# Scan stage: three VectorE sums become accumulating transfers within SBUF

**Profiler page.** The page is one execution under the profiler, slowest core; times in us unless marked ns, Lnnn a source line. Parts: engine busy times, 40 slices in busy tenths (PEclk is TensorE's granted clock), DMA queues, the critical chain, the costliest instruction groups (busy, mean ns, idle before and its releaser), DMA issues. The chain is left out here.

```text
span 13370.7 us, 227528 instructions
## 1 busy us (share of the span) xinstructions
PE 10073.0 (75%) x79508; PEld 7480.1 (56%) x79508; DVE 10838.4 (81%) x22723; ACT 9336.7 (70%) x21751; POOL 4891.2 (37%) x4455
## 2 busy tenths in 40 slices
PE   7888888888888886777777777777777776455544
PEld 5666666666676665555555555555555554123343
DVE  6777777777777773599999999999999999999910
ACT  6888888888888885566767667666666666467710
POOL 4444454444444442112112112112112112178856
PEclk9999999999999997777777777777777777677755
DMA  3333333333333332111121121111211211076544
GB/s 71 79 84 88 84 79 79 80 87 88 79 79 79 84 86 69 32 53 52 48 56 50 49 56 49 52 53 48 56 50 48 57 45 38 17 139 123 105 79 69
DMA packets 1599947, 907.59 MB, mean 68 GB/s; under 512 B 60693, under 2 KB 1537368, under 8 KB 1598820
## 3 DMA queue, kind: packets, MB, share of 16 engines
q1 hardware_dynamic: 1345060, 756.57, 23.7%
q10 hardware_dynamic: 207104, 102.79, 2.7%
q0 software_dynamic: 46656, 33.68, 2.0%
HBM read 567.56 MB, written 325.32 MB: 67 GB/s over the span
## 5 line engine op out<-in xcount | busy, mean ns | idle before, releaser
L1237 PEld LDWEIGHTS s_pW<-s_XU,s_vh 128*128 128x128 f32 x6272 | 1416.1, 261 | 1969.7 <-ACT s_XU L1108 1699.7
L1237 PE MATMUL s_pW<-s_XU,s_vh 128*128 128x64 f32 x6272 | 1492.9, 331 | 1071.6 <-ACT s_XU L1108 1071.6
L1108 ACT ACTIVATE s_XU<-s_pW,s_zb 128x64 f32<-128x64 f32 x3136 | 992.5, 316 | 1790.1 <-PE s_pW L1237 1739.5
L833 POOL TENSOR_TENSOR s_rst<-s_var,s_epst 128x16 f32<-128x16 f32 (+1 forms) x100 | 141.7, 1417 | 3907.2 <-DVE s_var L80 3907.2
L1266 PE MATMUL s_pG<-s_wg,s_XNT 128*128 128x384 f32 (+1 forms) x3200 | 1507.3, 560 | 37.6 <-ACT s_Z L1087 37.6
L409 ACT ACTIVATE KB<-pV,qkb 32x392 f32<-32x392 f32 x2048 | 1189.6, 581 | 25.9 <-PE pV L499 1.9
L249 POOL TENSOR_TENSOR SS<-SS,mx 128x784 f32<-128x784 f32 x512 | 769.5, 1503 | 805.0 <-DVE mx L342 804.8
L1204 PEld LDWEIGHTS s_pY<-s_hident,s_XU 128*128 128x128 f32 (+1 forms) x3200 | 751.7, 305 | 177.7 <-issue 129.5
L257 POOL TENSOR_TENSOR XR<-XR,pbias 112x512 f32<-112x512 f32 x448 | 571.8, 1276 | 648.7 <-DMA XR<-in_x_dram 648.7
L461 ACT ACTIVATE XH<-XR,nm,rs 112x128 f32<-112x128 f32 x1792 | 731.3, 482 | 90.4 <-POOL nm L268 81.8
L507 PE MATMUL pS<-KB,QT 128*64 128x196 f32 x8192 | 793.2, 336 | 0.0
(11 more groups left out here) (262 smaller groups left out, 29675.0 us busy)
## 6 DMA issues: line engine op xcount, KB each, us to landing
XL<-in_x_dram SPq DMA_DIRECT2D x64, 1568.0 KB, 12.4
XR<-in_x_dram SPq DMA_DIRECT2D x64, 1568.0 KB, 18.0
x_dram<-XR SPq DMA_DIRECT2D x64, 1568.0 KB, 8.1
xh_dram<-XH SPq DMA_DIRECT2D x64, 1568.0 KB, 8.1
e_X<-out_dram SPq DMA_DIRECT2D x64, 1568.0 KB, 15.0
s_XQ<-xh_dram ACTq DMA_DIRECT2D x384, 256.0 KB, 2.8
out_dram<-s_IN SPq DMA_DIRECT2D x96, 1024.0 KB, 5.9
e_W<-in_w_dram SPq DMA_DIRECT2D x128, 256.0 KB, 3.2
```

Of the source, the lines that this page charges most:

```text
L1108: act.activation(XU[j % 2][:, t, :], pW[t // R % 2][:, B * (t % R):B * (t % R) + B], ACT.Tanh, bias=zb[:, 0:1], scale=0.5).then_inc(u_sb, 1)
L1237: pe.matmul(pW[t // R % 2][:, B * (t % R):B * (t % R) + B], vh[:], before, start=False, stop=True, skip_group_check=True).then_inc(z_ps, 1)
```

**Starting point.**

| what | value |
|---|---|
| time, median of 3 runs (13394.42 to 13395.24) | 13394.81 us |
| the profiled execution: its own time, its span | 13372.47 us, 13370.7 us |
| busy over the span: PE, PEld, DVE, ACT, POOL | 75%, 56%, 81%, 70%, 37% |
| busy from 6000 to 11000 us (scan stage): PE, DVE, ACT, POOL | 3738, 4752, 3436, 885 us |
| granted TensorE clock in that stretch | 0.75 |
| DMA share of the 16 engines in that stretch | 0.19 |
| residual on ScalarE, copy of 128x512 (L1078) | 0.58 us |
| as large, Identity with a bias (L1143) | 0.69 us |

**Reference program.**

```python
x = x + attention(layer_norm(x))                 # layer 0, windows of 7 x 7
t = x.reshape(64, 3136, 128)
t = t + recurrent_ffn(layer_norm(t))             # step by step over the tokens
x = t.reshape(64, 56, 56, 128)
x = x + gated_scan(layer_norm(x), Wf, Wi, Wd, A, B)   # layer 1: A and B are complex spectra
t = x.reshape(64, 3136, 128)
x = t + experts(layer_norm(t))                   # 8 of the tokens for each expert
```

**Modification.** Three VectorE operations leave the group: the sum of the B product's two parts (BX + Dl), the sum of the scan's two halves, and the sum with the residual. GpSimd issues three transfers from SBUF to SBUF in their place that add to what stands at the destination: Dl onto BX, the state XN onto X2, and the input term Wv onto X2. The residual's own buffer X2 is then stored instead of IN, and is loaded again once the store has landed. The last two products write XN and Wv in the layout of the residual, each in two halves; the factor 0.5 on the state's sum moves into ScalarE's copy of the residual as a bias of 0.5. Waits go over from VectorE's counts to the landing of the transfers. Its core (semaphores declared: `first_added`, `both_added`):

```diff
@@ -780,3 +780,3 @@
                 c, s = divmod(o, NO)
-                wait(sp, dv, (o - NX + 1) * NV)
+                wait(sp, x3_st, (o - NX + 1) * 16)
                 sp.dma_start(X2[o % NX][0:size(c)], tokens(x1_d, OS * s, OS, c)).then_inc(x2_ld[o % NX], 16)
@@ -793,6 +793,4 @@
                     c, s_ = divmod(o, NO)
-                    sp.wait_ge(dv, o * NV + NV)
-                    sp.dma_start(tokens(x3_d, OS * s_, OS, c),
-                                 IN[0:size(c)].rearrange("t r b c -> t (r b c)").rearrange("t (b c) -> t b c", b=OS)
-                                 ).then_inc(x3_st, 16)
+                    sp.wait_ge(both_added, (o + 1) * 16)
+                    sp.dma_start(tokens(x3_d, OS * s_, OS, c), X2[o % NX][0:size(c)]).then_inc(x3_st, 16)
             sp.wait_ge(x3_st, NGR * 16)
@@ -815,3 +813,21 @@
+            def add_state(o):
+                n = size(o // NO)
+                pool.wait_ge(dv, o * NV + NV - 2)
+                pool.dma_start(X2[o % NX][0:n].rearrange("t b c -> t (b c)"), XN[0:n].rearrange("t b c -> t (b c)"),
+                               accum_op=ALU.add).then_inc(first_added, 16)
+            def add_input(o):
+                n = size(o // NO)
+                pool.wait_ge(dv, o * NV + NV)
+                pool.wait_ge(first_added, (o + 1) * 16)
+                pool.dma_start(X2[o % NX][0:n].rearrange("t b c -> t (b c)"),
+                               Wv[0:n].rearrange("t r b c -> t (r b c)"),
+                               accum_op=ALU.add).then_inc(both_added, 16)
             for j, s, oc, o, scan, prep in slots():
+                if o is not None and o >= 1:
+                    add_input(o - 1)
                 if scan and s == NO - 2:
@@ -819,3 +835,3 @@
                     pool.wait_ge(raw_d, j + 1)
-                    wait(pool, bx_d, (j - 1) * NO)
+                    wait(pool, bp, (j - 1) * NO)
                     pb = par_b[j % 2][0:tj]
@@ -842,2 +858,10 @@
                     pool.tensor_tensor(sa[0:tj], sa[0:tj], phalf[0:tj], ALU.pow).then_inc(mag_d, 1)
+                if oc is not None:
+                    tc = size(oc // NO)
+                    pool.wait_ge(bp, oc + 1)
+                    pool.dma_start(BX[0:tc].rearrange("t r b c -> t (r b c)"), Dl[0:tc].rearrange("t r b c -> t (r b c)"),
+                                   accum_op=ALU.add).then_inc(bx_d, 16)
+                if o is not None:
+                    add_state(o)
+            add_input(NGR - 1)
@@ -899,3 +923,3 @@
-            def turned_by(tc, out, of, coef, part_sem, sem_, n):
+            def turned_by(tc, out, of, coef, part_sem):
@@ -907,4 +931,2 @@
                 dve.tensor_tensor(Dl[0:tc], of[:, ::-1], by(C), ALU.mult).then_inc(part_sem, 1)
-                dve.wait_ge(part_sem, n + 1)
-                dve.tensor_tensor(flat(out[0:tc]), flat(out[0:tc]), flat(Dl[0:tc]), ALU.add).then_inc(sem_, 1)
@@ -980,2 +1002,5 @@
+                    def grouped(v):
+                        return flat(v).rearrange("t (b c) -> t b c", b=OS)
                     def both(v):
@@ -997,5 +1022,4 @@
                     after(6)
-                    dve.wait_ge(bx_d, o + 1)
+                    dve.wait_ge(bx_d, (o + 1) * 16)
                     wait(dve, wv_d, o)
-                    wait(dve, x3_st, o * 16)
                     did(dve.tensor_tensor(flat(inp), flat(dl), flat(bx), ALU.mult))
@@ -1005,3 +1029,6 @@
                     after(7)
-                    turned_by(tm, Wv, inp, a, wp_d, wv_d, o)
+                    wait(dve, both_added, o * 16)
+                    turned_by(tm, Wv, inp, a, wp_d)
+                    dve.wait_ge(wp_d, o + 1)
+                    dve.tensor_tensor(flat(wv), flat(wv), flat(dl), ALU.add).then_inc(wv_d, 1)
                     dve.wait_ge(am, o * NA + 3)
@@ -1015,3 +1042,3 @@
                         dve.wait_ge(pb_d, j)
-                    turned_by(tc, BX, XN[0:tc].rearrange("t b (r c) -> t r b c", r=2), par_b[oc // NO % 2], bp, bx_d, oc)
+                    turned_by(tc, BX, XN[0:tc].rearrange("t b (r c) -> t r b c", r=2), par_b[oc // NO % 2], bp)
                 if o is not None:
@@ -1021,2 +1048,4 @@
                         dve.wait_ge(n_ps, oc * NQ + NQ)
+                        dve.wait_ge(bp, oc + 1)
+                    wait(dve, first_added, o * 16)
                     did(dve.scalar_tensor_tensor(f1[:, 1], t1, -1.0, d1, ALU.add, ALU.mult))
@@ -1038,10 +1067,9 @@
                     after(20)
-                    did(dve.scalar_tensor_tensor(rows(wv), both(f0[:, 0]), 1.0, rows(wv), ALU.add, ALU.mult))
-                    did(dve.scalar_tensor_tensor(rows(inp), both(f0[:, 1]), 1.0, rows(inp), ALU.add, ALU.mult))
+                    for r in range(2):
+                        did(dve.scalar_tensor_tensor(XN[0:tm, :, HC * r:HC * r + HC], f0[:, 0], 1.0, wv[:, r],
+                                                     ALU.add, ALU.mult))
                     after(22)
-                    did(dve.scalar_tensor_tensor(flat(wv), flat(wv), 0.5, flat(inp), ALU.add, ALU.add))
-                    after(23)
-                    did(dve.tensor_tensor(flat(inp).rearrange("t (b r c) -> t b r c", b=OS, r=2),
-                                          X2[o % NX][0:tm].rearrange("t b (r c) -> t b r c", r=2),
-                                          wv.rearrange("t r b c -> t b r c"), ALU.add))
+                    for r in range(2):
+                        did(dve.scalar_tensor_tensor(grouped(wv)[:, :, HC * r:HC * r + HC], f0[:, 1], 1.0, inp[:, r],
+                                                     ALU.add, ALU.mult))
                 if scan and s == NO - 2:
@@ -1077,3 +1105,4 @@
                 act.wait_ge(y_ps, oc * NQ + q + 1)
-                act.copy(X2[oc % NX][0:tc, Q * q:Q * q + Q, :].rearrange("t b c -> t (b c)"), pY[0:tc, :]).then_inc(x2_d, 1)
+                act.activation(X2[oc % NX][0:tc, Q * q:Q * q + Q, :].rearrange("t b c -> t (b c)"), pY[0:tc, :], ACT.Identity,
+                               bias=cols[0:tc, 1:2]).then_inc(x2_d, 1)
@@ -1119,4 +1148,4 @@
                             act.wait_ge(rs_d, oc + 1)
-                            wait(act, dv, (oc - 1) * NV)
-                            wait(act, bx_d, oc)
+                            wait(act, first_added, (oc - 1) * 16)
+                            wait(act, bp, oc)
                             wait(act, n_ps, oc * NQ)
@@ -1152,3 +1181,4 @@
                         if conv:
-                            act.wait_ge(bx_d, oc + 1)
+                            act.wait_ge(bp, oc + 1)
+                        wait(act, first_added, o * 16)
                         act.activation(f1[:, 0], t1, ACT.Square, bias=cols[0:tm, 2:3]).then_inc(am, 1)
@@ -1163,3 +1193,3 @@
                     act.wait_ge(g_sb, oc * OS + OS)
-                    act.wait_ge(bx_d, oc + 1)
+                    act.wait_ge(bx_d, (oc + 1) * 16)
                     act.activation(Dl[0:tc], Z[0:tc], ACT.Exp).then_inc(sp_d, 1)
```

More of the change, by code:

```diff
@@ L720, in scan_phase @@
         x2_ld = [sem(f"x2_ld{i}") for i in range(NX)]
-        x3_st = sem("x3_st")
+        x3_st = sem("x3_st"); first_added = sem("first_added"); both_added = sem("both_added")
         d_ld = sem("d_ld"); d_ps = sem("d_ps")
```

**Outcome.** The edit hardly moved the run time (-0.3%).

The changed kernel takes 13347.25 us (median of 6 runs, 13336.03 to 13381.59) against 13392.88 (6 runs, 13384.38 to 13395.24): ratio 0.997, 95% interval 0.9957 to 0.9983, so 46 us or 0.3% faster. The forecast was 13,280 us, 115 us faster. The profiled execution of the changed kernel is the slowest of its runs (13381.59 us, span 13379.6); that of the kernel before (13372.47 us) is faster than any of that kernel's six runs.

A forecast was written before the change was run, and what follows sets the result against it. ScalarE and TensorE were taken to set the recurrence's pace, VectorE only the last groups. Terms of -142 (wait), -20 (last groups) and +42 (bias) summed to -120 us; predicted 13,280 us, range 13,190 to 13,430.

The forecast's parts named there:

- VectorE's saving: Scan stage: VectorE loses about 6.6 us a group, some 650 us over 100 groups, most of it off the path.
- main term: One group in four: ScalarE's 5.9 us wait for GpSimd comes back, as VectorE reaches late statistics 6.6 us earlier; 142 us.
- The bias in the residual's copy: ScalarE's path, four copies a group: each grows from 0.58 to 0.69 us, costing 42 us.
- The end of the stage: Last groups, no recurrence beside them, bound by VectorE: five times about 5 us, less a longer tail, 20 us gained.
- The transfers: Adding transfers within SBUF: about 8.3 us for 1 MB; up to about 12.7 us each fits in ScalarE's pace.
- the way to slower: Accumulation taking 16 us from issue to landing: group about 67 us, time 13,880 us; chance of slower 0.24.

**Why the prediction promised too much.**

The prediction was 13,280 us; measured were 13347.25 us after 13392.88. The direction was right, the sum was not (its terms make 120 us, the time stated 115, measured were 46), and its terms missed in different ways. Times of a stretch are differences between the starts of ScalarE's exponentials, one to a group.

The main cause: VectorE's saving of 6.5 us a group reaches the end only in the last eight groups, which run beside half a recurrence or none: 242.5 us for four became 217.3, and 239.1 became 212.6, 52 us together. In the 22 chunks beside a full recurrence it bought nothing (5482.4 us before, 5495 and 5509 in two profiles after). Put back alone, one of the three VectorE sums (2.29 us) lengthened the last eight groups by 18.5 us, 2.3 each, and the full chunks not at all (5485.4 us).

The forecast's main term was that one wait in each chunk would vanish: ScalarE waited 5.9 us there for GpSimd, which had waited for VectorE's statistics, and VectorE would now reach these 6.6 us earlier, 142 us in all. This step failed. The statistics of a chunk's first group need the residual that ScalarE itself writes in step 4 of that slot. Before, they began only 2.5 us after that copy had ended (start us, duration; ScalarE, VectorE, GpSimd and ScalarE again, with the idle time before it in brackets):

```profile
7946.31 0.58 ACT L1078 COPY s_X<-s_pY 128x512 f32<-128x512 f32 x1
...
7949.37 3.18 DVE L915 BATCH_NORM_STATS2 s_st<-s_X 128x6 f32<-128x128 f32 x16
...
7953.55 2.20 POOL L833 TENSOR_TENSOR s_rst<-s_var,s_epst 128x16 f32<-128x16 f32 x1 [63.73 <-DVE s_var L80]
7955.83 4.84 POOL L835 TENSOR_TENSOR s_rst<-s_rst,s_nhalf 128x16 f32<-128x16 f32 x1
7960.74 0.69 POOL L837 TENSOR_TENSOR s_nmr<-s_mean,s_rst 128x16 f32<-128x16 f32 x1
...
7961.47 1.65 ACT L1124 ACTIVATE s_f<-s_X,s_nmr,s_rst 128x128 f32<-128x128 f32 x4 [5.95 <-POOL s_nmr L837]
```

The changed kernel at the same place:

```profile
7968.76 0.68 ACT L1106 ACTIVATE s_X<-s_pY,s_cols 128x512 f32<-128x512 f32 x1
...
7969.48 3.19 DVE L937 BATCH_NORM_STATS2 s_st<-s_X 128x6 f32<-128x128 f32 x16 [2.31 <-ACT s_X L1106]
...
7981.58 1.66 ACT L1153 ACTIVATE s_f<-s_X,s_nmr,s_rst 128x128 f32<-128x128 f32 x4 [3.51 <-POOL s_nmr L853]
```

VectorE now stands 2.31 us in front of the statistics. From the copy's end to the normalised tokens the loop through VectorE and GpSimd takes 12.1 us (7981.58 - 7969.44), and ScalarE reaches that point on its own 3.5 us earlier. However early VectorE is, 3.5 to 3.8 us of the wait stay. The trace of before had it: of the 5.9 us at most 2.5 could go, 60 us over 24 chunks, not 142.

Even the 2.3 us that did go (54 us in 24 waits) are missing from the full chunks. The bias in the residual's copy, charged with 42 us, explains little of this: with the plain copy back the 22 chunks took 5482.2 us, 13 less than in the nearer profile, while two profiles of the unaltered changed kernel are 14 us apart. ScalarE's 0.1 us a copy mostly became a longer wait for TensorE (1158.9 instead of 1132.1 us in a stretch of 4000 us with 256 copies).

The rest went, as far as these runs tell, to TensorE. With GpSimd's power replaced by a product the wait fell by another 1.3 us, and the same chunk still took 249.17 us: the first slot lost 1.7 us, the third gained 1.4, with as many products but a granted clock of 0.73 for 0.78. And with TensorE kept busy, by six products a slot that nobody reads, in the pause that ScalarE's exponentials leave it, the changed kernel's 22 full chunks became 20 us shorter than those of the kernel before treated alike (5462.0 against 5482.5), where without the products they are 13 to 27 us longer. So in the changed kernel TensorE's clock has a part in holding the chunk. In the kernel before, the time did not move with these products, at a clock of 0.81 instead of 0.75; ScalarE only waited longer for the path through VectorE, 7.3 us instead of 5.9. This does not clear the clock there, since its lower level returns at the same places in 18 of the 22 full chunks of that kernel too. The granted clock is a mean of two levels, 1.2 and 2.4 GHz. The Trainium skill, page "TensorE: Matmul & The Clock Gate", Part 1, says that the gate sets the clock by how busy TensorE has been recently; the trace agrees, since the six products a slot, put into a pause of up to 7.3 us, raised it from 0.75 to 0.81. That the chunk comes back to 249.17 us in kernels whose work differs, with the clock's steps repeating from chunk to chunk, points to the two holding each other; how they do is not shown by these runs.

The end of the stage was put at 20 us, for five groups of 5 us less a longer tail. It gave 52 us in eight groups, of which 5 us return behind the last exponential (92.6 to 97.4 us up to GpSimd's first product of the expert stage). The four groups beside the half chunk had been counted to the recurrence's pace, though it runs only 16 steps a slot there.

The transfers were sized well enough: about 8.3 us was the estimate, 7.0 us is measured, and VectorE never waits for a landing, so the way to slower did not open. The Trainium skill, page "DMA: Bandwidth & Descriptors", Anatomy of one DMA, gives a fit of 2.0 us and 436 GB/s for a transfer issued by GpSimd. By it 1 MB would take an estimated 4.4 us; adding within SBUF took 7.0 here, and the measurement decides.

The medians differ by 41 to 46 us, near the 47 that 52 less 5 make; the profiled spans do not show it (13370.7 us before, 13379.6 and 13361.2 after). The profiled execution of before has an expert stage of 1631.8 us where the seven other profiles have 1650 to 1655, and the stretch up to the first tanh varies from 5286 to 5299 us over all eight; the change touches neither, and what moves them is open.

**What to carry to other kernels.**

Before pricing a wait that is to vanish, follow its chain back once round: if it passes through the waiting engine itself, as here by its own residual copy, only the gap between that copy's end and the next engine's start can be won (2.5 of 5.9 us here). Work taken off an engine counts in those stretches where that engine ends last; list them apart, as the eight groups with a thin recurrence here gave the whole gain. Where TensorE runs between two clock levels, a few us taken from another engine may come back as time at the lower one, so compare the granted clock slot by slot before looking for a new wait.

**What the runs showed of the hardware.**

GpSimd's sums and products of 128x16 elements end with the VectorE operation beside them, about 0.08 us behind it. In the changed kernel with GpSimd's power replaced by a product, the first of three such operations takes 1.15 us where VectorE runs operations of 1.22 us, and in a chunk's first group, beside VectorE operations of 2.3 us, all three take over 2.1 us; in the stage's first group, with no VectorE operation beside them, each took 0.22 us (start us, duration; VectorE, then GpSimd):

```profile
6697.45 2.28 DVE L930 TENSOR_TENSOR s_Wv<-s_IN,s_par_a 128x2048 f32<-128x2048 f32 x1
6699.65 2.31 DVE L931 TENSOR_TENSOR s_Dl<-s_IN,s_par_a 128x2048 f32<-128x2048 f32 x1
6701.99 2.29 DVE L1033 TENSOR_TENSOR s_Wv<-s_Wv,s_Dl 128x2048 f32<-128x2048 f32 x1
...
6697.62 2.19 POOL L849 TENSOR_TENSOR s_rst<-s_var,s_epst 128x16 f32<-128x16 f32 x1 [11.31 <-DVE s_var L80]
6699.89 2.15 POOL L851 TENSOR_TENSOR s_rst<-s_rst,s_epst 128x16 f32<-128x16 f32 x1
6702.12 2.25 POOL L853 TENSOR_TENSOR s_nmr<-s_mean,s_rst 128x16 f32<-128x16 f32 x1
```

The Trainium skill, page "SBUF — State Buffer", Who interferes with whom, says that a VectorE instruction with two inputs in SBUF contends with a GpSimd instruction that reads it; these rows agree. It is why ScalarE's wait for the three became only 1.3 us shorter with the product: in that group the power went from 4.86 to 2.15 us, but the operation behind it from 0.67 to 2.25.

Three transfers of 1 MB to a group, 100 GB/s instead of 51, did not visibly lengthen ScalarE's operations beside them: the normalised tokens took 488 to 490 ns in the two kernels without the transfers and 487 to 497 ns in the five profiles with all three.
